# Whole tiles and tiles of two experts' halves for the routed rows of a mixture-of-experts layer, with weight splitting and routing begun in the last attention ticks

### What does this kernel compute?

```python
x = x + attention(layernorm(x), ...)          # 4 heads of 64, chunks of 64 tokens
h = layernorm(x)
raw = einsum('bsd,ed->bse', h, centroids)
_, top_idx = top_k(sigmoid(raw + routing_bias), 2)
top_w = softmax(take_along_axis(sigmoid(raw), top_idx))
shared = einsum('bsnf,ndf->bsd', gelu(einsum('bsd,nfd->bsnf', h, Wfc_sh)), Wproj_sh)
routed = sum over the two chosen experts e of top_w[e] * (gelu(h @ Wfc_r[e].T) @ Wproj_r[e].T)
x = x + h + shared + routed
```

### Which lines change?

The routed rows are laid out in 32 tiles of one expert and 4 tiles whose two 128-row halves can each have their own expert, 36 instead of 39; the number of the expert is looked up for each half. An expert's rows beyond its whole tiles go into one half where 128 rows hold them, else into one more whole tile. In the program's order the 4 pair tiles stand first; their up product is done for each half by itself (`up_pair`), and all 32 routed pieces are waited for ahead of the first of them. Pieces 0 to 15 of the routed weights are loaded and split in the last two full attention ticks (one in every second slot), the others in the early units, up to three after one unit. The room of attention's buffers is reordered so that those 16 pieces lie on buffers whose last readers are done by then. The picking of the experts, the ranking product and the positions move into the tick after those (slots 0, 6 and 7); before, they stood between the first early units. `GROUPS` is 8, `RT_PIECES` 32, `XT` 256, `P` 128.

```diff
-R_TILES = TOK * TOPK // XT + N_RT - 1
+FULL_TILES = TOK * TOPK // XT
+PAIR_TILES = N_RT * P // XT
+R_TILES = FULL_TILES + PAIR_TILES
...
-RANK_STEP = 2
-TABLE_STEP = 7
+TABLE_STEP = 3
 LANE_TILES = 8
 LANES_HOT = TOPK * TTOK // LANE_TILES
-LOADS = [2] * 9 + [1] + [2] * 6 + [1]
+EP = 16
+ROUTER_AT = [(0, GROUPS + 3), (7, GROUPS + 3)]
+RANK_AT = (6, GROUPS + 3)
+ROUTER_STEPS = {0: (2,), 1: (3,), 2: (4, 5), 3: (6,)}
+EARLY_AT = {(slot, t): (SLOTS_A // 2) * (t - GROUPS - 1) + slot // 2
+            for t in (GROUPS + 1, GROUPS + 2) for slot in range(1, SLOTS_A, 2)}
+LOADS = [1, 1, 1, 0, 0, 3, 3, 3, 3, 1]
 TABLE_ROOM = (RT_PIECES - 13) * PIECE
 TABLE_PIECE = RT_PIECES - 13
-assert sum(LOADS) == RT_PIECES
+assert EP + sum(LOADS) == RT_PIECES and len(LOADS) == N_SH * EARLY
...
+            PIECES_AT = {(6, 0): range(0, 4), (6, 1): range(4, 7), (6, 2): range(7, 8), (6, 3): range(8, 9),
+                         (7, 0): range(9, 12), (7, 1): range(12, 15), (7, 2): range(15, 16)}
...
+            for p in range(EP, EP + 2):
+                load_piece(p)
...
+            def split_high(p):
+                act.wait_ge(rw_in[p % 2], 16 * (p // 2 + 1))
+                if p == 0:
+                    act.wait_ge(*fr.full(GROUPS - 1, "X"))
+                    act.wait_ge(edges_kept, 2 * GROUPS)
+                if p == EP // 2:
+                    act.wait_ge(*bk.full(GROUPS - 1, f"Z{LEVELS - 1}"))
+                    act.wait_ge(tt_ready, GROUPS)
+                    act.wait_ge(masked, (LEVELS - 1) * GROUPS)
+                    act.wait_ge(v_products, GROUPS - 1)
+                    act.wait_ge(o_ready, GROUPS - 1)
+                if p == TABLE_PIECE:
+                    act.wait_ge(table_done, 1)
+                act.activation(piece(SH_PIECES + p, 0), wstage[:, p % 2:p % 2 + 1, :], ACT.Copy,
+                               scale=W_SCALE).then_inc(rw_high, 1)
+            def extras(slot, t):
+                split_piece(slot, t)
+                if (slot, t) in EARLY_AT:
+                    split_high(EARLY_AT[slot, t])
+                if (slot, t) == ROUTER_AT[0]:
+                    act.wait_ge(kept, 1)
+                    act.wait_ge(route_in, 16 * ROUTE_IN)
+                    act.activation(scr["sc"], logits[:], ACT.Sigmoid).then_inc(scored, 1)
+                    act.wait_ge(route, 1)
+                    act.activation(scr["bl"], scr["z"], ACT.Sigmoid).then_inc(scored, 1)
+            run_attention(front, back, tail, ahead, up=up_piece, extra=extras)
...
+            def up_pair(n, c, slots, x_halves):
+                for f in range(2):
+                    cols = slice((2 * c + f) * P, (2 * c + f + 1) * P)
+                    parts = [(d, hw, hx) for d in range(DB) for hw, hx in ((0, 0), (0, 1), (1, 0))]
+                    for k, slot in enumerate(slots):
+                        for q, (d, hw, hx) in enumerate(parts):
+                            last = pe.matmul(up_bank(n, c)[:, f * XT + k * P:f * XT + (k + 1) * P], weight(slot, d, hw, cols),
+                                             x_halves[:, hx, d, k * P:(k + 1) * P], start=(q == 0), stop=(q == len(parts) - 1))
+                last.then_inc(up_done, 1)
...
+            def rank_at(slot, t):
+                if (slot, t) == RANK_AT:
+                    rank_rows()
+            run_attention(front, back, tail, ahead, down=down_piece, up=up_piece, extra=rank_at)
...
-                    return pe.value_load(eid[0:1, bass.ds(t.i, 1)], min_val=0, max_val=(SLOTS - 1) * PIECES)
+                    return pe.value_load(eid[0:1, bass.ds(XB * t.i + e, 1)], min_val=0, max_val=(SLOTS - 1) * PIECES)
                 return e
+            def paired(t):
+                return t.routed and isinstance(t.g, int) and t.i < PAIR_TILES
             def up(t, e):
                 n = t.unit(e)
-                if t.routed and isinstance(t.g, int) and t.i < N_RT:
-                    if t.i == 0:
-                        pe.wait_ge(routed, 1 + N_SH)
-                    pe.wait_ge(rw_low, PIECES * (t.i + 1))
-                slot = slot_of(t, e)
+                if t.routed and isinstance(t.g, int) and t.i == 0:
+                    pe.wait_ge(routed, 1 + N_SH)
+                    pe.wait_ge(rw_low, RT_PIECES)
+                slots = [slot_of(t, c) for c in range(XB)] if paired(t) else [slot_of(t, e)]
                 pe.wait_ge(x_low, t.turn + 1)
                 for c in range(4):
                     pe.wait_ge(h_low, 4 * n + (c - 3))
-                    up_part(n, c, slot, xs[t.par])
+                    if paired(t):
+                        up_pair(n, c, slots, xs[t.par])
+                    else:
+                        up_part(n, c, slots[0], xs[t.par])
             def down(t, e):
                 n, b = t.unit(e), t.unit_par(e)
-                slot = slot_of(t, e)
+                slots = [slot_of(t, c) for c in range(XB)] if paired(t) else [slot_of(t, e)] * XB
                 pe.wait_ge(h_low, 4 * n + 4)
                 pe.wait_ge(y_out, n - 1)
                 for c in range(XB):
-                    last = down_part(b, c, slot)
+                    last = down_part(b, c, slots[c])
                 last.then_inc(down_done, 1)
...
             def router(part):
                 if part == 0:
+                    dve.wait_ge(*tl.empty(GROUPS - 1, "logits"))
+                    dve.sem_inc(kept, 1)
+                    dve.wait_ge(route_in, 16 * ROUTE_IN)
+                    then(dve.tensor_tensor(r["z"], logits[:], over_tiles(r["biasc"]), ALU.add))
+                    then(dve.memset(r["onec"], 1.0))
                     dve.wait_ge(scored, 2)
                     pick(r["oh1"])
                     then(dve.scalar_tensor_tensor(r["bl"], r["oh1"], -2.0, r["bl"], ALU.mult, ALU.add))
-                if part == 1:
                     pick(r["oh2"])
                     dve.tensor_tensor(r["mask"], r["oh1"], r["oh2"], ALU.add).then_inc(mask_ready, 1)
-                if part == 2:
+                if part == 1:
                     dve.wait_ge(ranked, 1)
                     for e in range(N_RT):
@@ -1713,51 +1771,68 @@
                     steps = r["kc"].unsqueeze(1).to_broadcast([P, N_RT, X_TILES])
                     then(dve.tensor_tensor(r["cmp"], whole, steps, ALU.is_gt))
                     then(dve.tensor_reduce(r["nb"], r["cmp"], AX_X, ALU.add))
-                    then(dve.tensor_scalar(r["nb"], r["nb"], 1.0, None, ALU.max))
+                    then(dve.tensor_scalar(r["used"], r["nb"], float(XT), None, ALU.mult))
+                    then(dve.tensor_tensor(r["half"], r["inc"][:, TTOK - 1, :], r["used"], ALU.is_gt))
+                    full, halves = r["ends"][:, 0:N_RT], r["ends"][:, N_RT:2 * N_RT]
                     then(dve.tensor_tensor_scan(r["tb"], r["onec"][:, 0:N_RT], r["nb"], 0.0, ALU.mult, ALU.add))
+                    then(dve.tensor_tensor_scan(halves, r["onec"][:, 0:N_RT], r["half"], 0.0, ALU.mult, ALU.add))
+                    then(dve.tensor_scalar(full, r["tb"], float(XB), None, ALU.mult))
+                    then(dve.tensor_scalar(r["first"], r["tb"][:, N_RT - 1:N_RT], float(FULL_TILES), float(XB), ALU.max, ALU.mult))
+                    then(dve.tensor_scalar(halves, halves, r["first"], None, ALU.add))
                     then(dve.tensor_tensor(r["start"], r["tb"], r["nb"], ALU.subtract))
                     then(dve.tensor_scalar(r["start"], r["start"], float(XT), None, ALU.mult))
+                    then(dve.tensor_tensor(r["shift"], halves, r["half"], ALU.subtract))
+                    then(dve.tensor_tensor(r["shift"], r["shift"], full, ALU.subtract))
+                    then(dve.tensor_scalar(r["shift"], r["shift"], float(P), None, ALU.mult))
                     then(dve.tensor_tensor(r["pos"], r["inc"], count, ALU.subtract))
                     then(dve.tensor_tensor(r["pos"], r["pos"], rank, ALU.add))
+                    then(dve.tensor_tensor(r["over"], r["pos"], over_tiles(r["used"]), ALU.is_ge))
                     then(dve.tensor_tensor(r["pos"], r["pos"], over_tiles(r["start"]), ALU.add))
-                if part == 3:
+                    then(dve.tensor_tensor(r["over"], r["over"], over_tiles(r["shift"]), ALU.mult))
+                    then(dve.tensor_tensor(r["pos"], r["pos"], r["over"], ALU.add))
...
+            def split_low(p):
+                dve.wait_ge(rw_high, p + 1)
+                dve.scalar_tensor_tensor(piece(SH_PIECES + p, 1), wstage[:, p % 2:p % 2 + 1, :], W_SCALE,
+                                         piece(SH_PIECES + p, 0), ALU.mult, ALU.subtract).then_inc(rw_low, 1)
+            def extras(slot, t):
+                split_piece(slot, t)
+                if (slot, t) in EARLY_AT:
+                    split_low(EARLY_AT[slot, t])
+                if (slot, t) in ROUTER_AT:
+                    router(ROUTER_AT.index((slot, t)))
+            run_attention(front, back, tail, ahead, down=down_piece, up=up_piece, extra=extras)
...
+            def between(k):
```

(101 more changed lines are left out.)

14 lines of the change are left out of this document (6 added, 8 removed).

### What does the profiler show before the change?

How to read it: one execution, slowest core, us unless ns; L and a number is a source line. 1 busy time by engine, 2 the same in 40 slices (tenths; PEclk the granted TensorE clock), 3 DMA queues, 4 the chain that set the end, 5 groups by cost and what they waited for, 6 DMA issues and landing times.

```text
span 1309.2 us, 25913 instructions
## 1 busy us (share of the span) xinstructions
PE 1159.3 (89%) x9428; PEld 998.4 (76%) x9429; DVE 696.5 (53%) x1198; ACT 636.3 (49%) x1144; POOL 375.4 (29%) x302
## 2 busy tenths in 40 slices
PE   2586877898989899987899799999999999999897
PEld 1365765677778787876688689789999999999786
DVE  2677556575767566444278955533333333333466
ACT  2564444556655565341476446544444444444332
POOL 0325242433334233512000221111111111110676
PEclk9787677899999999988999899999999999999999
DMA  3112020202011010120343234311111111112666
GB/s 123 42 40 65 1 73 1 73 2 65 18 49 33 9 57 19 48 65 9 105 133 127 81 109 145 120 39 49 48 47 48 48 47 49 50 49 64 185 180 174
DMA packets 60631, 87.91 MB, mean 67 GB/s; under 512 B 7376, under 2 KB 50000, under 8 KB 60432
## 3 DMA queue, kind: packets, MB, share of 16 engines
q1 hardware_dynamic: 52976, 66.19, 15.9%
q0 software_dynamic: 7584, 20.72, 5.8%
HBM read 60.93 MB, written 25.95 MB: 66 GB/s over the span
## 4 chain that ended last, share of the span: by engine, by line
PE 73%; DVE 12%; ACT 7%; POOL 4%; issue 3%; DMA 2%; SPq 0%; ACTq 0%; DVEq 0%; POOLq 0%
PE ps L1304 25%; PE ps L1295 24%; PE ps L1152 5%; PE ps L1214 3%; PE ps L1142 3%; PE ps L1257 2%; PE ps L1126 2%; PE ps L1221 2%; DVE W L1451 2%; PE ps L1361 2%; POOL W L873 1%; PE ps L1275 1%; DVE late_room L1632 1%; ACT W L1007 1%; ACT W L891 1%
## 5 line engine op out<-in xcount | busy, mean ns | idle before, releaser
L1295 PE MATMUL ps<-late_room,W 128*128 128x256 f16 x3408 | 407.6, 281 | 19.5 <-DVE late_room L1774 12.3
L1295 PEld LDWEIGHTS ps<-late_room,W 128*128 (+1 forms) x3408 | 342.1, 101 | 71.1 <-DVE late_room L1774 9.1
L1304 PE MATMUL ps<-W,late_room 128*128 (+1 forms) x3408 | 387.1, 273 | 1.5 <-DVE late_room L1632 1.2
L1304 PEld LDWEIGHTS ps<-W,late_room 128*128 128x128 f16 x3408 | 334.5, 98 | 43.7 <-issue 1.5
L1037 ACT ACTIVATE ps<-ps 128x512 f32<-128x512 f32 x284 | 165.5, 583 | 385.8 <-PE ps L1295 385.2
L1632 DVE SCALAR_TENSOR_TENSOR late_room<-ps,late_room 128x512 f16<-128x512 f32 x284 | 188.9, 688 | 260.7 <-ACT late_room L1042 260.6
L1042 ACT ACTIVATE late_room<-ps 128x512 f16<-128x512 f32 x284 | 162.7, 596 | 2.5
L1451 DVE SCALAR_TENSOR_TENSOR W<-W 128x512 f32<-128x512 f32 x144 | 113.3, 788 | 13.2 <-ACT W L910 9.8
L1152 PE MATMUL ps<-W 128*128 128x512 f16 x384 | 99.4, 404 | 1.5 <-DVE W L1626 1.5
L891 ACT COPY W<-ps 128x512 f32<-128x512 f32 x112 | 61.2, 589 | 76.6 <-PE ps L1214 45.6
L1126 PE MATMUL ps<-idt,W 128*128 128x128 f32 x256 | 39.9, 303 | 58.5 <-ACT W L1028 31.2
(11 more groups left out here) (163 smaller groups left out, 1324.3 us busy)
## 6 DMA issues: line engine op xcount, KB each, us to landing
wstage<-in_w_ffn SPq DMA_DIRECT2D x40, 512.0 KB, 4.2
ys_d<-late_room SPq DMA_DIRECT2D x39, 256.0 KB, 2.1
late_room<-in_x SPq DMA_DIRECT2D x8, 512.0 KB, 4.8
W<-in_x SPq DMA_DIRECT2D x8, 512.0 KB, 4.1
x2n_d<-W SPq DMA_DIRECT2D x8, 512.0 KB, 3.0
base_d<-W SPq DMA_DIRECT2D x8, 512.0 KB, 3.7
late_room<-base_d SPq DMA_DIRECT2D x16, 256.0 KB, 4.3
acc_d<-late_room SPq DMA_DIRECT2D x12, 256.0 KB, 2.2
```

The source lines that it names most:

```text
L1295: last = pe.matmul(up_bank(n, c)[:, f * XT:(f + 1) * XT], weight(slot, d, hw, cols), x_halves[:, hx, d], start=(q == 0), stop=(q == len(pa ...
L1304: last = pe.matmul(down_bank(b)[:, c * D:(c + 1) * D], hs[b][:, hh, f, c * P:(c + 1) * P], weight(slot, DB + f // 4, hw, cols), start=(q = ...
```

### How fast was the old version?

| what | value |
|---|---|
| median of 3 runs | 1307.6 us (1306.39 to 1312.49) |
| the profiled execution | 1311.01 us, its span 1309.2 us |
| TensorE matmul busy | 1159.3 us (89%), 9428 matmuls |
| VectorE busy | 696.5 us (53%) |
| ScalarE busy | 636.3 us (49%) |
| GpSimd busy | 375.4 us (29%) |
| chain of waits that ended last | TensorE 73%, VectorE 12%, ScalarE 7%, GpSimd 4% |
| mean granted TensorE clock | 0.941 of full speed |

### Did it help?

Change in run time: -0.61%.

| kernel | median | lowest to highest | runs |
|---|---|---|---|
| before | 1312.4 us | 1299.5 to 1314.8 | 14 |
| changed | 1303.2 us | 1295.4 to 1307.1 | 14 |

The ratio is 0.9939, with a 95% interval of 0.9912 to 0.9967: 9.2 us by the medians. The profiled executions have spans of 1309.2 and 1301.2 us, 8.0 us apart. The prediction said 1289 us, within 1279 to 1299. The direction is as forecast; the size is 9.2 us where 18.7 were forecast.

The account below looks back on a forecast made before the run. From 900 us on TensorE was taken as the bound. The terms summed as 1307.6 - 32.7 + 3 + 5 + 8 + 2 - 4 = 1288.9 us; predicted 1289 us, 1279 to 1299 in 8 of 10 cases.

Parts of the forecast that it names:

- The four tiles with two experts: First product of the four pair tiles: 96 matmuls of 128 columns at 62 ns, 5.95 us for 5.2, some 3 us more.
- The three tiles less: Routed tiles on TensorE's path: three of 39 go at 10.9 us each, 32.7 us less.
- Splits in the last attention ticks: Sixteen pieces split on VectorE and ScalarE where TensorE already waits: 5 us more, of 39 us of added engine time.
- The router's bubble: Before the first early tile: picking hides behind the downs, ranking and some 7 us of scans and small steps don't; 8 us more.
- What the early units give back: After 640 us: of 11.7 us that TensorE waited for x, h and issue, perhaps 4 us given back.
- the wait for all 32 pieces: Ahead of the first routed tile: waiting for every piece puts the last split behind a down, 2 us more.

### Why was the prediction right in its direction and wrong in its size?

**The main cause.** The four tiles with two experts cost 16.8 us more than four whole ones, not 3. With them computed as whole tiles and everything else left, the four took 45.4 us instead of 60.4. The prediction priced their up product at 62 ns for a matmul of 128 columns, from a table product whose 64 matmuls of 156 columns took 70 ns each. The array does better than that: with constant weight addresses the 96 weight loads and matmuls took 5.36 us, 55.8 ns each. The step that failed is this term: it took the price from matmuls whose addresses are constants. Here every half has its own expert, the address is worked out for each half anew, and 64 register operations of 46 ns, 2.94 us, stand in the same instruction stream: 83.6 ns per matmul.

The operations come on top of handing out the matmuls and don't run beside it: without them the product was 2.67 us shorter. By that, 8.03 - 2.94 us for 96 pairs of weight load and matmul is some 53 ns a pair for handing them out, an estimate. A whole tile's up product has 48 pairs and 32 operations, by the same estimate 4.0 us, and its array time of 5.24 us hides them: its last address was ready 1.8 us before its last matmul, in a pair tile 0.1 us. Halving the columns doubles pairs and operations and keeps the array time, so that the instruction stream sets the pace. The array's clock then hardly mattered: the first pair tile's up product took 8.5 us at a granted clock of 0.76, the third 8.5 us at 1.00. The second part of the cost follows from the first: TensorE's sequencer comes out of such an up product with nothing run ahead, so loading the two experts' numbers for the next down product shows as a pause of 1.1 us, three times; with constant addresses in the up product and the same loads two of the three pauses were 0.31 us and one, which also waited for VectorE, 0.40.

On the array's own rate the Trainium skill, page "TensorE: Matmul & The Clock Gate", section "Wait — 56ns, not 53.3ns?", gives 55.8 ns for a matmul of 128 columns at the full clock. The run with constant addresses agrees, at 55.8 ns. The same page's section "Back-to-back issue gap" gives about 81 ns for 128 columns where every matmul has a weight load of its own. That run had one for each of its matmuls and contradicts it here; the measurement decides, and the changed kernel's 83.6 ns is the weights' addresses and not the weight loads.

**The three tiles less: right.** Predicted 32.7 us, all on the path. The kernel before with 36 tiles and nothing else changed had a ratio of 0.9748 (0.9668 to 0.9828), which 32.7 us would give.

**Splits in the last attention ticks: 5 predicted, 1.6 shown.** 39 us of engine time went into the ticks where TensorE already waited. In the pair of traces the last downs in the ticks began 4.5 us later, which looks like the forecast, but by luck. Of that 1.6 us lie in the last part of the ticks, counted from the first down product of the last full tick: 51.2 us in the changed kernel and in three others that keep these splits, 49.6 in the kernel before and in its version with 36 tiles. The other 2.9 us are what one execution differs from another by. That down product began at 588.4 and 593.0 us in the two traces without these splits, 590.7 in the mean, and at 586.6 to 595.2 us in the four with them, 591.0 in the mean. The term was put too high, and no run took the splits out alone.

**The router's bubble: right, 8 predicted, 9.1 measured.** Picking did not quite hide: the constants were issued 7 us later, relative to the start of the downs 2.5 us later, with VectorE blocked until they came, and the picks ended 2.07 us behind the downs. The ranking and 8 us of scans and small steps then stood alone. With the positions computed one step later the passage took 15.8 us instead of 22.6, and the early units 1.5 us more, so 5.3 us of this were order and not lack of time on VectorE.

**What the early units give back: 4 us predicted, with 2 us for the wait for all 32 pieces.** Together -2 us were predicted, and it was +0.5 us in the early units and -5.9 behind the fourth routed tile. The sum was off by 3.4 us and the account was wrong. The early units gave nothing (117.7 and 118.2 us). A wait of 6.6 us for VectorE among the router's later steps went, but others came. ScalarE's wait ahead of its part of a split, in the changed kernel between 700 and 783 us:

```profile
ACT W L1101 <- DMA wstage<-in_w_ffn: 22.0, 4, 8.0
```

VectorE stood behind it (15.3 us in four waits): after a unit up to three pieces are split, and the third waits until its load has come through one of the two buffers. TensorE's wait of 2.7 us for the low half of a tile, at 755 us, stands behind a split that had to wait so. Its wait of 1.5 us at 706 us does not: there VectorE had run 6.4 us of the router's table steps. In the kernel before with 36 tiles the early units took 114.7 us, so against that trace the changed kernel lost 3.5 us in them. And the wait for the last split wasn't new. The kernel before had it at its eighth routed tile. Its timeline, and then that of the changed kernel:

```profile
846.42 1.22 DVE L1784 SCALAR_TENSOR_TENSOR W<-wstage,W 128x1024 f16<-128x1024 f32 x1
848.79 8.03 PEld L1295 LDWEIGHTS ps<-late_room,W 128*128 x48 [3.30 <-issue]
```

```profile
780.18 1.21 DVE L1848 SCALAR_TENSOR_TENSOR W<-wstage,W 128x1024 f16<-128x1024 f32 x1
...
783.31 2.95 PE L1349 MATMUL ps<-late_room,W 128*128 128x128 f16 x26 [4.69 <-issue]
```

The profile names no releaser for either ("issue"), but both come right after the last split's low half, which the program waits for there; what follows is the loading of the expert's number, once before and twice now. The distance bears it out. From the end of the last split to the up product it was 1.14 to 1.22 us in the three traces with one number to load there, and 1.77 to 1.92 us in the three with two, though the split ended anywhere from 771 to 849 us. In the changed kernel the first load of a number starts 0.2 us behind the split's end at 781.4 us:

```profile
L1426 PEldq TENSOR_LOAD <-eid x96: 296/307/510, 781.6 to 1286.4; - x96
```

The stop of before cost 3.0 us and another 2.9 us because the next up product ran for 8.1 us instead of 5.2: 5.9 us that are gone behind the fourth routed tile, against 4.7 in the early units. The 2.9 us are luck of one execution: with 36 tiles the same stop was followed by an up product of 5.25 us.

Together: -18.7 us predicted, +13.8 for the pair tiles, +1.1 for the bubble, -0.5 for the ticks, -3.4 for what the waits gave back. That is -7.7, and -8.0 in the traces. The two 2.9 us that only this pair of traces shows, one against the change and one for it, cancel. Against the kernel before with 36 tiles the changed one pays 16.7 us for the pair tiles, 9.1 for the bubble, 3.5 in the early units and 1.6 in the ticks and saves the stop of 3.0, 27.9 in all; by the medians it is 28.0. The predicted sum also started from 1307.6 us, where the median of 14 runs is 1312.4 us: of the 14.3 us that the measured time lies above that sum, 4.8 come from the start and 9.5 from the change. For these inputs the pairing bought nothing: each expert's rows padded to 256 fill exactly 36 tiles, and the kernel before with its number of tiles cut to 36 took 1275.2 us, 28 us less than the changed one. That kernel holds only for rows that need no more than 36 whole tiles.

### What carries over to other kernels?

A matmul whose weights are found through a register costs the sequencer time of its own; before a product is cut into narrower matmuls, add the register operations that the pieces bring to the time for handing out the matmuls, and compare the sum with the array time. Here the run with constant addresses bounds the second part at 55.8 ns a pair: 96 pairs and 64 operations are then 8.3 us against 5.4 of array time (8.0 to 8.5 measured), 48 pairs and 32 operations 4.2 against 5.2. The operations alone, 2.9 us, would have looked as if they could be hidden. A price for a short instruction is taken from one with the same kind of address, not only of the same size. When waits are moved, look for where the old one stood: it may have been paid already, and the sum of the move is the difference of the two.

### What did the runs show of the hardware that was not expected?

- With constant addresses, 96 matmuls of 128 columns, each with its own weight load, ran at 55.8 ns. The LDWEIGHTS records of that run show a median of 98 ns each, so such a record's duration isn't the pace of the loads.
- From the end of the last split to the up product behind it, with one expert's number to load and an address to make of it, the kernel before took 1.15 us; the changed kernel, with two numbers, 1.9 us. So a number costs some 0.8 us where nothing hides it.
- The same stop of 3.0 us ahead of the eighth routed tile was followed by an up product of 8.1 us at a granted clock of 0.63 in the kernel before and of 5.25 us at 1.00 in its version with 36 tiles. So this stop was followed by the lower clock in one execution and not in another, which is worth 2.9 us here and adds to what two executions differ by.
